# Two gathered linear layers: another grouping of the pairs, and x loads issued by ScalarE

**Profiler page.** The page is one execution under the profiler, slowest core; times in us unless marked ns, Lnnn a source line. Parts: engine busy times, 40 slices in busy tenths (PEclk is TensorE's granted clock), DMA queues, the critical chain, the costliest instruction groups (busy, mean ns, idle before and its releaser), DMA issues.

```text
span 50.4 us, 1216 instructions
## 1 busy us (share of the span) xinstructions
PE 46.2 (92%) x389; PEld 33.2 (66%) x389; DVE 29.3 (58%) x72; ACT 24.6 (49%) x44; POOL 12.6 (25%) x24
## 2 busy tenths in 40 slices
PE   1999999799999999998999999999999999999900
PEld 1779796379366666496787598666666686676700
DVE  1100292556876749694556846378696999536520
ACT  0650463055496699209579059950805300994000
POOL 3300000050014052283050640008288280000000
PEclk9999999999999999999999999999999999999999
DMA  0499999999999999999999999999997000065381
GB/s 0 99 384 392 366 358 359 387 368 356 379 372 390 387 371 361 377 382 367 379 372 373 377 390 389 387 387 385 369 379 259 33 0 0 4 217 199 106 268 52
DMA packets 10600, 14.84 MB, mean 294 GB/s; under 512 B 914, under 2 KB 5730, under 8 KB 10594
## 3 DMA queue, kind: packets, MB, share of 16 engines
q1 hardware_dynamic: 10496, 14.68, 82.9%
q10 hardware_dynamic: 98, 0.08, 0.5%
HBM read 12.67 MB, written 2.10 MB: 293 GB/s over the span
## 4 chain that ended last, share of the span: by engine, by line
PE 72%; DMA 13%; SPq 7%; issue 2%; DVE 1%
PE ps_prod L467 27%; PE ps_prod L499 27%; DMA w_nat<-in_w 13%; PE ps_xT L441 5%; PE ps_x1T L485 3%; PE ps_turn L485 3%; SPq L146 3%; PE ps_turn L452 2%; PE ps_turn L441 2%; SPq L157 2%; SPq L149 1%; SPq L140 1%; PE ps_turn L516 1%; PE ps_prod L516 1%; PE ps_xT L485 1%
## 5 line engine op out<-in xcount | busy, mean ns | idle before, releaser
L262 ACT ACTIVATE w_ring<-w_T 128x512 f32 x30 | 16.7, 620 | 8.6 <-PE ps_prod L499 7.8
L232 POOL TENSOR_TENSOR out_all<-out_all,x_ring 128x256 f32<-128x256 f32 x16 | 11.7, 730 | 28.1 <-DVE out_all L350 27.3
L467 PE MATMUL ps_prod<-w_all,xT_ring 128*64 128x256 f32 x128 | 15.9, 382 | 0.2 <-ACT xT_ring L242 0.2
L499 PE MATMUL ps_prod<-w_ring,x1T_ring 128*64 128x256 f32 x120 | 14.8, 383 | 0.0
L467 PEld LDWEIGHTS ps_prod<-w_all,xT_ring 128*64 128x64 f32 x128 | 9.1, 136 | 4.9 <-issue 0.8
L499 PEld LDWEIGHTS ps_prod<-w_ring,x1T_ring 128*64 128x64 f32 x120 | 8.8, 136 | 4.0 <-issue 1.1
L330 DVE TENSOR_TENSOR x_ring<-ps_prod,x_all 128x256 f32<-128x256 f32 x16 | 6.8, 424 | 5.1 <-PE ps_prod L467 4.5
L346 DVE TENSOR_TENSOR out_all<-ps_prod,out_all 128x256 f32<-128x256 f32 x15 | 6.3, 423 | 4.6 <-PE ps_prod L499 4.2
L350 DVE STREAM_TRANSPOSE out_all<-sum_cols 128x256 f32<-128x256 f32 x16 | 6.9, 434 | 0.0
L242 ACT ACTIVATE xT_ring<-ps_xT 128x512 f32<-128x512 f32 x6 | 3.6, 594 | 3.0 <-PE ps_xT L441 3.0
L524 PE MATMUL ps_x1T<-warm 128*128 128x256 bf16 x19 | 3.8, 375 | 1.1 <-DVE warm L355 1.1
(11 more groups left out here) (43 smaller groups left out, 26.9 us busy)
## 6 DMA issues: line engine op xcount, KB each, us to landing
w_all<-in_w SPq DMA_DIRECT2D x30, 256.0 KB, 7.8
w_nat<-in_w SPq DMA_DIRECT2D x4, 512.0 KB, 5.1
x_all<-in_x SPq DMA_DIRECT2D x8, 256.0 KB, 7.3
out<-out_all SPq DMA_DIRECT2D x7, 256.0 KB, 5.0
w_all<-in_w SPq DMA_DIRECT2D x4, 128.0 KB, 6.1
out<-out_all SPq DMA_DIRECT2D x1, 128.0 KB, 1.7
out<-out_all SPq DMA_DIRECT2D x2, 64.0 KB, 1.7
tables<-in_tables ACTq DMA_DIRECT2D x1, 80.0 KB, 3.2
```

The lines of the kernel that those rows point to most:

```text
L232: nc.gpsimd.tensor_tensor(out_all[:, pair, :], out_all[:, pair, :], x1_ring[:, pair % 8, :], ALU.add).then_inc(rest_ready, 1)
L262: last = nc.scalar.activation(w1_ring[:, b % 8].rearrange("p k o -> p (k o)"), w1_T[:, bass.ds(subs[b % 8], 1)].rearrange("p a k o -> p (a ...
L467: last = nc.tensor.matmul(ps_prod0[pair % 2][half, 0:D], xT_ring[:, j % 4, k, u, half], w0_all[:, 2 * pair + h, k, :], start=(k == 0), sto ...
L499: last = nc.tensor.matmul(ps_prod1[pair % 2][half, 0:D], x1T_ring[:, pair % 8, k, half], w1_ring[:, (2 * pair + h) % 8, k, :], start=(k == ...
```

**Starting point.**

| what | value |
|---|---|
| median of 3 runs | 52.43 us (52.22 to 52.73) |
| profiled execution | 52.24 us, its span 50.4 us |
| TensorE busy | 46.2 us, 92% of the span |
| VectorE, ScalarE, GpSimd busy | 29.3, 24.6, 12.6 us |
| granted TensorE clock | 1.00 in all stretches |
| TensorE busy from 12 to 46 us | 33.78 of 34 us |
| DMA from 12 to 38 us | 375 to 382 GB/s |

**Computes.**

```python
# x: (32, 64, 256); c, s: one category and one subject id for each of the 32 rows
W, b = L0_weight[c], L0_bias[c]                     # 64 tables of 256 x 256
x = x + (jnp.einsum('bli,bio->blo', x, W) + b[:, None, :])
V, d = L1_weight[s], L1_bias[s]                     # 8 tables of 256 x 256
x = x + (jnp.einsum('bnh,boh->bno', x, V) + d[:, None, :])
```

**Change tried.** The turns of layer 1 are cut otherwise (pairs 3 and 4 alone, 5 and 6 together, 7 alone), which moves their PSUM banks, waits and places in the programs of TensorE and VectorE. The loads of x for duos 2 to 7 leave SyncE's program and are issued by ScalarE, between its copies; SyncE keeps the W0 loads in the same order. The diff, cut to its core:

```diff
-TURNS = [(0,), (1,), (2,), (3, 4), (5,), (6, 7), (8,), (9,), (10, 11), (12, 13), (14, 15)]
+TURNS = [(0,), (1,), (2,), (3,), (4,), (5, 6), (7,), (8,), (9,), (10, 11), (12, 13), (14, 15)]
...
-        xT_bank = [ps_xT, ps_xT, ps_xT, ps_w1[2], ps_xT, ps_xT, ps_w1[2], ps_xT]
-        x1T_bank = [ps_x1T, ps_x1T, ps_w1[3], ps_x1T, ps_w1[3], ps_x1T, ps_w1[3], ps_x1T, ps_w1[3],
-                    ps_w1[2], ps_xT]
+        xT_bank = [ps_xT, ps_xT, ps_xT, ps_w1[2], ps_xT, ps_xT, ps_x1T, ps_xT]
+        x1T_bank = [ps_x1T, ps_x1T, ps_w1[3], ps_x1T, ps_w1[3], ps_x1T, ps_w1[3], ps_w1[2], ps_w1[3],
+                    ps_w1[2], ps_x1T, ps_xT]
...  SyncE
             load_w0(2, cats)
-            load_x(2)
             load_w0(3, cats)
...
-            load_x(3)
-            load_x(4)
...
-            load_x(5)
...
-            load_x(6)
...
-            load_x(7)
...  ScalarE
             copy_w1T(4)
+            load_x(2)
             copy_w1T(6)
...
             copy_xT(2)
+            load_x(3)
+            load_x(4)
             pick_w1(3, subs)
             subs = subjects(1)
-            pick_w1(4, subs)
-            pick_w1(5, subs)
+            for pair in range(4, 7):
+                pick_w1(pair, subs)
             copy_xT(3)
+            load_x(5)
             copy_xT(4)
-            pick_w1(6, subs)
+            load_x(6)
+            load_x(7)
             pick_w1(7, subs)
             subs = subjects(2)
             pick_w1(8, subs)
-            copy_xT(5)
-            pick_w1(9, subs)
-            copy_xT(6)
-            copy_xT(7)
-            pick_w1(10, subs)
-            pick_w1(11, subs)
+            for j in range(5, DUOS):
+                copy_xT(j)
+            for pair in range(9, 12):
+                pick_w1(pair, subs)
...  TensorE
             multiply_w0(4)
-            multiply_w0(5)
             transpose_x1(3)
             transpose_x(3)
             transpose_x(4)
             transpose_x1(4)
+            multiply_w0(5)
+            multiply_w1(3)
             multiply_w0(6)
-            multiply_w1(3)
             multiply_w1(4)
             multiply_w0(7)
             multiply_w0(8)
-            multiply_w1(5)
-            transpose_x(5)
             transpose_x1(5)
             transpose_x1(6)
+            transpose_x(5)
+            transpose_x1(7)
             transpose_x(6)
             transpose_x(7)
-            multiply_w1(6)
+            multiply_w1(5)
             multiply_w0(9)
             multiply_w0(10)
-            multiply_w1(7)
+            multiply_w1(6)
             multiply_w0(11)
             multiply_w0(12)
+            multiply_w1(7)
             multiply_w0(13)
             multiply_w1(8)
```

More of the change, by code:

```diff
@@ L190, in _ @@
             load_w0(5, cats)
-            load_x(3)
-            load_x(4)
             load_w0(6, cats)
             load_w0(7, cats)
-            load_x(5)
             cats = categories(2)
             load_w0(8, cats)
-            load_x(6)
-            load_w0(9, cats)
-            load_x(7)
-            load_w0(10, cats)
-            load_w0(11, cats)
+            for pair in range(9, 12):
+                load_w0(pair, cats)
             cats = categories(3)
@@ L239, in _, with load_x @@
         def _(act):
+            def load_x(j):
+                act.dma_start(x_all[:, 2 * j:2 * j + 2, :],
+                              x_pairs[2 * j:2 * j + 2].rearrange("j p d -> p j d")
+                              ).then_inc(x_loaded[j], 16)
             def copy_xT(j):
@@ L391, in _ @@
             copy_out(2)
-            for pair in range(4, 6):
-                add_x(pair)
-                spread_sum(pair)
+            add_x(4)
+            spread_sum(4)
             copy_x1T(3)
             copy_x1T(4)
+            add_x(5)
+            spread_sum(5)
+            copy_out(3)
             add_x(6)
             spread_sum(6)
-            copy_out(3)
             copy_out(4)
@@ L403, in _ @@
                 spread_sum(pair)
+            for turn in range(5, 8):
+                copy_x1T(turn)
             copy_out(5)
-            copy_x1T(5)
-            copy_x1T(6)
-            copy_out(6)
             for pair in range(9, 11):
@@ L410, in _ @@
                 spread_sum(pair)
-            copy_out(7)
-            for pair in range(11, 14):
+            copy_out(6)
+            for pair in range(11, 13):
                 add_x(pair)
                 spread_sum(pair)
+            copy_out(7)
+            add_x(13)
+            spread_sum(13)
             copy_out(8)
@@ L418, in _ @@
                 spread_sum(pair)
-            for turn in range(7, len(TURNS)):
+            for turn in range(8, len(TURNS)):
                 copy_x1T(turn)
@@ L435, in transpose_x @@
                     pe.wait_ge(w1_by_act, 4)
+                elif j == 6:
+                    pe.wait_ge(x1T_ready, 6)
                 elif j:
-                    pe.wait_ge(xT_ready, (1, 2, 2, 3, 5, 4, 6)[j - 1])
+                    pe.wait_ge(xT_ready, (1, 2, 2, 3, 5, 5, 6)[j - 1])
                 for k in range(K):
@@ L472, in transpose_x1 @@
             def transpose_x1(turn):
[L473 to L476, removed]
+                if turn in (7, 10, 11):
+                    pe.wait_ge(xT_ready, {7: 4, 10: DUOS - 1, 11: DUOS}[turn])
                 elif turn == 2:
@@ L479, in transpose_x1 @@
                 elif turn:
-                    pe.wait_ge(x1T_ready, 1 if turn == 1 else turn - 1)
+                    pe.wait_ge(x1T_ready, (1, 1, 2, 3, 4, 5, 5, 7, 8)[turn - 1])
                 for u, pair in enumerate(TURNS[turn]):
```

**Estimate beforehand.** TensorE was taken to bound the kernel where the change acts; 0.2 us won against some 0.3 us lost meant no change: 52.5 us, range 51.8 to 53.5 us.

**Effect.** The edit cost 14.3% of the run time.

| | before | after |
|---|---|---|
| median of 10 runs | 52.53 us (52.15 to 53.37) | 60.86 us (59.64 to 61.9) |
| ratio | 1 | 1.1435, 95% interval 1.1369 to 1.1502 |
| profiled execution, its span | 52.24 us, 50.4 us | 60.16 us, 58.3 us |
| TensorE busy | 46.2 us | 49.6 us |

The kernel became 14% slower. The ratios here leave out runs in a slower state, in which some of the runs of the changed kernel fell (61.5 to 61.9 us); its other runs took 59.64 to 60.24 us.

The account below looks back on a forecast made before the run.

Parts of the forecast that it names:

- the landing of x: Duos 3 and 4 on ScalarE's queue: x lands near 21.5 to 22.5 us, a TensorE wait of 0 to 0.6 us.
- The first assumption: ScalarE's own queue lands loads quickly: 80 KB landed in 3.2 us, against 7.3 us on SyncE's queue.
- The second assumption: Loads of x of duos 3 and 4: 512 KB at half of 375 GB/s take 2.7 us.
- The better number: On the SyncE queue a load lands after 7.3 us.
- Two moments: x of duos 3 and 4 leaves at about 17.9 us instead of 13.1 us and is wanted at 21.9 us.
- The sum: Whole kernel: 0.2 us won, some 0.3 us lost, hence no change.
- The feared effect: x of duo 2 pushes ahead of W0 of pair 2, wanted at 14.85 us: 0 to 0.4 us lost.
- The clock: TensorE runs at the full granted clock from about 12 us to 47.9 us; no term for a slower clock.
- The gain: TensorE's 0.19 us wait before the product at 23.43 us, on ScalarE's copy of turned x, should go.
- The strongest way to the other side: x on ScalarE's queue lands late in three batches, each stalling TensorE 0.4 us: 53.5 us; slower by over 1%: 0.33.
- ScalarE's issues: Two x loads, 0.94 us to issue, ahead of six picks of 3.22 us: hidden by ScalarE's later 2.04 us idle.
- The number of switches between multiplying and transposing: On TensorE from pair 3 on: stays the same; only the order inside the blocks moves.

**Why the prediction was wrong.**

The prediction was 52.5 us with no change; the kernel took 60.86 us, slower by a ratio of 1.1435 (1.1369 to 1.1502).

**The main cause.** ScalarE issues x of duos 3 and 4 at 17.8 us, 4.1 us before TensorE needs them, but a load of x took 6.7 to 8.7 us from issue to landing while W0 streamed. TensorE, which bounds this kernel, stood idle for x for 5.03 us (1.09 us for duo 2, 3.06 and 0.88 us for duos 3 and 4), and its clock was at half for about 7 us, which made it 2 us later still at that place; its last products end 7.91 us later than before. With only the six issues moved to ScalarE at those points, and the old grouping, the kernel was slower by a ratio of 1.137 (1.125 to 1.149); with the same six issues on the same queue but 2 to 10 us earlier in ScalarE's program, by 1.019 (1.010 to 1.028). With the loads put late on SyncE instead, it was slower by 1.169 (1.155 to 1.184). So it is the moment of issue, not the queue.

**The step that failed: the landing of x.** The prediction put x of duos 3 and 4 at 21.5 to 22.5 us, from two assumptions, and a wait of 0 to 0.6 us. They landed at 25.0 and 27.0 us, and the waits were 3.9 us. The first assumption was that ScalarE's own queue answers quickly, from a load of 80 KB that landed in 3.2 us. That load was issued at 1.31 us, before the first packet of SyncE's W1 loads (1.83 us); the DMA engines were at work by the time that its own packets came. The packet records of the changed kernel's trace show what comes later:

| ScalarE's queue in the changed kernel | issue, us | first packet | last packet done | bytes |
|---|---|---|---|---|
| tables | 1.31 | 3.43 | 3.91 | 81,984 |
| x of duo 2 | 10.25 | 14.14 | 16.40 | 262,208 |
| x of duos 3 and 4 | 17.80 | 21.56 | 26.51 | 524,416 |
| x of duos 5 to 7 | 26.19 | 29.91 | 36.11 | 786,624 |

From the issue to the first packet 3.7 to 3.9 us pass, against 2.1 us for the tables. The second assumption was half of 375 GB/s, 2.7 us for both loads. They took 4.95 us (26.51 less 21.56), which is 106 GB/s, 28% of the 375 GB/s that all queues moved then. The tables, at 171 of 363 GB/s from 3.43 to 3.91 us, had come near half.

The Trainium skill, page "DMA: Bandwidth & Descriptors", section "Issuing engines are not separate DMA queues", says that DMAs started by different engines run on the same 16 DMA engines and interleave, and that starting them on several engines saves only the time of issuing. The trace agrees: the DMA engines moved 377 to 382 GB/s with x on a queue of its own and 375 to 382 GB/s with it behind W0, and x of duo 3, issued late, took 7.2 us on ScalarE's queue and 8.5 us on SyncE's.

The better number stood in the prediction itself and was set aside: the median of 7.3 us to landing of the x loads on SyncE. 17.9 us and 7.3 us make 25.2 us; duo 3 landed at 25.0 us.

**Two moments that were met by chance.** The prediction had x of duos 3 and 4 issued at about 17.9 us and wanted at 21.9 us; measured were 17.80 and 21.95 us. Both rest on the lateness of x of duo 2, which was not foreseen there. The issue came with ScalarE's copy of duo 2, which started 0.98 us later than before (17.80 against 16.82 us). And in the new order the product of pair 5, 0.86 us, stands behind the transposes of duos 3 and 4: with the new grouping and x loaded by SyncE as before, they began at 21.17 us. The sum, too, put some 0.3 us against two terms of 0 to 0.6 and 0 to 0.4 us, whose middles make 0.5 us.

**Duo 2.** The prediction feared that x of duo 2 would push ahead of W0 of pair 2, for 0 to 0.4 us. It was x itself that came late: issued at 10.25 us, it landed 6.7 us later and cost a wait of 1.09 us. W0 of pair 2 did not suffer (its product started at 14.47 us). The feared effect shows when duo 2 is issued earlier: at 8.5 us, with the old grouping and all six loads early on ScalarE, the second W0 load of pair 2 took 6.9 us against 6.2 us before.

**The clock was left out.** All terms were reckoned at the full clock, as it was before. Within the 3.06 us without work the granted clock fell to half (24.7 to 31.6 us), and products of eight matmuls took 1.67 to 1.98 us instead of 1.03 to 1.08 us. With products of a zero tile in about half of those waits the clock stayed at 1.0 and TensorE reached the products of pairs 7 and 8 2.1 us earlier; only 1.0 us of that was left at the end, as the next late load took the rest. In whole times the two can't be told apart with certainty (ratios 1.134 and 1.1435, overlapping intervals).

**The gain.** The prediction counted 0.2 us won by the wait on ScalarE's copy. That wait did go, but the regrouping alone, with x loaded by SyncE as before, did not win: 53.42 us, ratio 1.019 (1.010 to 1.028). As the product of pair 5 now stands behind them, the transposes of duos 3 and 4 want x 0.7 us earlier, and their weight loads waited 0.20 and 0.23 us for it. Another 0.2 us went to a PSUM bank that VectorE was still emptying. The new grouping with all six loads in time was not run, so whether it gains anything then stays open.

**The strongest way to the other side** was named rightly, x late on ScalarE's queue, but sized at 0.4 us for each of three batches and 53.5 us. The first two batches cost 1.09 and 3.94 us, and the third nothing, since TensorE came to it about 7 us late. That also shows in the run with duos 2 to 4 issued early: there the third batch cost 2.44 us (1.15 and 1.29 us; a further 1.50 us went to W0 of pairs 1 and 2).

**What held.** ScalarE's issues did stay hidden, though the two took 2.04 us and not 0.94 us: behind its picks ScalarE still waited 1.95 us for TensorE. But that slack came from TensorE's lateness. The prediction counted six picks of 3.22 us; the change puts eight there, 4.27 us, and with the new grouping and x loaded by SyncE ScalarE went from them to its next copy with hardly a pause (21.81 to 21.95 us). The number of switches between multiplying and transposing, and the matmuls themselves, did not change.

**What to carry to other kernels.**

To move a load to another queue or another place is to choose a new moment of issue: take the time to landing from loads of the same size under the same traffic, here 6.5 to 10.5 us, and require that lead; the landing time of a smaller load at the start of the kernel, 3.2 us, misled here. Take the moment of need from the new order, not from the old one. An engine that issues a load behind a step that itself waits for the consumer's progress ties the load to the consumer: nothing then runs ahead, and each late load delays the next issue. Where TensorE bounds the kernel, reckon a wait of some microseconds with the slower clock behind it.

**What the runs showed of the hardware.**

- On ScalarE's queue the time from issue to first packet was nearly the same in all runs that load x there, 3.7 to 4.0 us, for the first load of each batch of x, wherever its issue stood between 7.8 and 26.2 us, and 2.1 us for the tables at the start (1.31 to 3.43 us); for single x loads on SyncE's queue it was 4.5 us (8.96 to 13.48 us) to 6.3 us (16.20 to 22.47 us) in the kernel before. What fills these microseconds no run here shows.
- With W0 queued on SyncE, ScalarE's queue moved 106 GB/s in the changed kernel and 112 GB/s with the same loads issued 2 to 10 us earlier and the old grouping (1,311,040 bytes from 17.52 to 29.18 us), about 0.3 of the whole. The Trainium skill, page "DMA: Bandwidth & Descriptors", section "Queues, rings and completion order", says that each DMA engine goes round between the queues that have work for it, packet by packet; the trace agrees that neither queue holds the other up entirely, and shows the share, less than half, for x in pieces of 1 KB beside W0 in pieces of 2 KB.
- One DMA issue held ScalarE's queue for 0.37 to 0.50 us, but 1.58 us for the second of two at 18.3 us in the changed kernel, and ScalarE's next picks stood behind it for 1.57 us.
- With the x loads put late on SyncE, TensorE waited 1.80, 1.79 and 1.80 us for x, up to 18.31, 26.72 and 36.40 us. Behind the first and the third wait the granted clock stood at half (0.50 to 0.51 from 20 to 23 us, 0.50 from 37 to 40 us); behind the second it stayed at 1.00 (26 to 29 us).
